# Cross-attention with 32 heads on eight cores: the row maxima spread over the keys in a high and a low part

## The diff under test

The row maxima are copied into an fp32r tile (the high part), and the copy is subtracted from them (the low part). The diagonals are made for both parts by one operation, which writes twice the elements. The ones and the diagonals are fp32r, and the spread is two products that are summed in PSUM, in place of one plain fp32 product. In the 15 full steps the spread stands two small steps of values (six products) later. In the last step its place among the products is as it was.

```diff
--- before.py
+++ after.py
@@ -64,8 +64,10 @@
         q_sb = sb("q_sb", [P, NG, B, 2, L])
         best = sb("best", [P, NJ, 2, PW])
         top = sb("top", [P, NJ, PW])
-        diag = sb("diag", [P, NJ, PW])
-        ones = sb("ones", [P, SC])
+
+        row_parts = sb("row_parts", [P, 2, NJ], F32R)
+        diag = sb("diag", [P, 2, NJ, PW], F32R)
+        ones = sb("ones", [P, SC], F32R)
         o_swap = sb("o_swap", [P, 3, L])
         o_rec = sb("o_rec", [P, L])
         o_odd = sb("o_odd", [P, L])
...
@@ -363,8 +367,10 @@
             def spread_top(t):
                 pe.wait_ge(diag_ready, t + 1)
                 nc.tensor.matmul(ps_m[0:SC, 0:NJ * PW], ones[0:PW, :],
-                                 diag[0:PW].rearrange("p j n -> p (j n)"),
-                                 start=True, stop=True).then_inc(spread_done, 1)
+                                 diag[0:PW, 0].rearrange("p j n -> p (j n)"), start=True, stop=False)
+                nc.tensor.matmul(ps_m[0:SC, 0:NJ * PW], ones[0:PW, :],
+                                 diag[0:PW, 1].rearrange("p j n -> p (j n)"),
+                                 start=False, stop=True).then_inc(spread_done, 1)
 
             def times_v(t, chunks=range(NCH)):
                 g = t % NG
@@ -445,9 +451,9 @@
                     score(LAST, 0)
                 project_v(t + 1, 0, 3)
                 turn_top(t)
-                project_v(t + 1, 3, 8)
+                project_v(t + 1, 3, 10)
                 spread_top(t)
-                project_v(t + 1, 8, 19)
+                project_v(t + 1, 10, 19)
                 if t == LAST - 1:
                     score(LAST, 1)
                 project_v(t + 1, 19, 24)
@@ -653,9 +659,16 @@
                 nc.vector.tensor_reduce(top_row, ps_m[0:PW, 0:NJ * SC].rearrange("p (j n) -> p j n", j=NJ),
                                         AX.X, ALU.max).then_inc(top_row_ready, 1)
                 dve.wait_ge(top_row_ready, t + 1)
-                nc.vector.tensor_tensor(diag[0:PW], ident[0:PW, 0:PW].unsqueeze(1).to_broadcast([PW, NJ, PW]),
-                                        top_row.unsqueeze(2).to_broadcast([PW, NJ, PW]),
-                                        ALU.mult).then_inc(diag_ready, 1)
+                nc.vector.tensor_copy(row_parts[0:PW, 0], top_row).then_inc(row_high_ready, 1)
+                dve.wait_ge(row_high_ready, t + 1)
+                nc.vector.tensor_tensor(row_parts[0:PW, 1], top_row, row_parts[0:PW, 0].bitcast(F32),
+                                        ALU.subtract).then_inc(row_low_ready, 1)
+                dve.wait_ge(row_low_ready, t + 1)
+                nc.vector.tensor_tensor(
+                    diag[0:PW].rearrange("p r j n -> p (r j) n"),
+                    ident[0:PW, 0:PW].unsqueeze(1).to_broadcast([PW, 2 * NJ, PW]),
+                    row_parts[0:PW].bitcast(F32).rearrange("p r j -> p (r j)").unsqueeze(2).to_broadcast(
+                        [PW, 2 * NJ, PW]), ALU.mult).then_inc(diag_ready, 1)
 
             def shift(t, i):
 
@@ -699,7 +712,7 @@
                                         ALU.subtract).then_inc(wk_lo_ready, 1)
 
             nc.vector.memset(eps[:, :], EPS)
-            nc.vector.memset(ones[:, :], 1.0).then_inc(consts_set, 1)
+            nc.vector.memset(ones[:, :].bitcast(F32), 1.0).then_inc(consts_set, 1)
             split_wk_lo(0)
             split_lo(0, 0)
             split_lo(0, 1)
```

More of the change, by code:

```diff
@@ L169, in build_program @@
         top_row_ready = sem("top_row_ready")
+        row_high_ready = sem("row_high_ready")
+        row_low_ready = sem("row_low_ready")
         diag_ready = sem("diag_ready")
```

## What the kernel has to compute

```
Q = x @ Wq.T + bq;  K = ctx @ Wk.T + bk;  V = ctx @ Wv.T + bv     # split into 32 heads of 16
scores = einsum('blhd,bvhd->bhlv', Q, K) / 4;  masked keys -> -inf
attn = softmax(scores, axis=-1)
h = x + einsum('bhlv,bvhd->blhd', attn, V) @ Wo.T + bo
out = (h - mean(h)) / sqrt(var(h) + 1e-5) * ln_g + ln_b
```

## The kernel as it stood

| what | value |
|---|---|
| time, median of 3 runs | 444.25 us (443.93 to 496.52) |
| the profiled execution, its own time | 444.79 us |
| its span, slowest core | 442.9 us (cores 438.8 to 442.9) |
| PE busy | 414.3 us (94%) |
| PEld (weight loads) busy | 356.8 us (81%) |
| DVE (VectorE) busy | 283.5 us (64%) |
| ACT (ScalarE) busy | 273.1 us (62%) |
| chain that ended last | PE 87%, DVE 4%, DMA 3%, ACT 3%, issue 1% |
| granted TensorE clock, cores | 0.981 to 0.991 |

### Profiler output for the unedited kernel

One profiled execution on the slowest core, in us unless ns is written; L12 is line 12 of the kernel. 1 busy time (PEld: TensorE's weight loads), 2 busy tenths in 40 slices (PEclk: granted clock), 3 DMA queues, 4 the chain that ended last, 5 costly groups with the idle time before them and its releaser, 6 DMA issues.

```text
span 442.9 us, 14143 instructions; the slowest of 8 cores (438.8 to 442.9 us)
## 1 busy us (share of the span) xinstructions
PE 414.3 (94%) x6489; PEld 356.8 (81%) x6489; DVE 283.5 (64%) x351; ACT 273.1 (62%) x378; POOL 23.1 (5%) x20
## 2 busy tenths in 40 slices
PE   1799999999999999999999999999989999999772
PEld 1698898979898888889898888989778888889551
DVE  2333564868776565768675565878686565847874
ACT  3533575686848384786847394777838384767651
POOL 1320000000000000000000000000020000003302
PEclk9899999999999999999999999999999999999986
DMA  6980000023400000022300000034300000000001
GB/s 183 277 293 1 0 1 4 1 53 93 139 1 1 3 1 4 1 88 89 109 1 1 3 1 3 2 94 138 120 2 3 1 3 1 2 3 1 3 1 44
DMA packets 5725, 19.65 MB, mean 44 GB/s; under 512 B 738, under 2 KB 866, under 8 KB 5410
## 3 DMA queue, kind: packets, MB, share of 16 engines
q1 hardware_dynamic: 5666, 18.75, 13.9%
HBM read 18.28 MB, written 0.46 MB: 42 GB/s over the span
## 4 chain that ended last, share of the span: by engine, by line
PE 87%; DVE 4%; DMA 3%; ACT 3%; issue 1%; POOL 0%; SPq 0%; DVEq 0%
PE ps_keys L349 11%; PE ps_o L383 9%; PE ps_k L308 7%; PE ps_v L331 7%; PE ps_v L333 6%; PE ps_v L332 6%; PE ps_k L310 6%; PE ps_k L309 6%; PE ps_k L331 4%; PE ps_k L332 4%; PE ps_v L308 4%; PE ps_k L333 4%; PE ps_v L310 3%; PE ps_v L309 3%; PE ps_m L365 3%; DMA p_ring_sb<-wvT 2%
## 5 line engine op out<-in xcount | busy, mean ns | idle before, releaser
L509 ACT ACTIVATE p_ring_sb<-ps_keys,mask_bias_sb 125x448 f32<-125x448 f32 x192 | 106.3, 640 | 30.2 <-PE ps_keys L349 30.2
L637 DVE TENSOR_TENSOR best_sb<-p_ring_sb,best_sb 125x896 f32<-125x896 f32 x64 | 69.9, 1093 | 68.2 <-ACT p_ring_sb L509 64.4
L665 DVE TENSOR_TENSOR p_ring_sb<-p_ring_sb,ps_m 125x1792 f32<-125x1792 f32 x48 | 94.4, 2017 | 18.9 <-PE ps_m L365 18.9
L515 ACT ACTIVATE p_ring_sb<-p_ring_sb 125x1792 f32<-125x1792 f32 x48 | 81.9, 1710 | 35.5 <-DVE p_ring_sb L665 35.5
L331 PE MATMUL ps_v<-wv_hi_sb,c_hi_sb 128*125 128x256 f32 x248 | 72.6, 293 | 0.0
L332 PE MATMUL ps_v<-wv_lo_sb,c_hi_sb 128*125 128x256 f32 x248 | 69.7, 281 | 0.0
L333 PE MATMUL ps_v<-wv_hi_sb,c_lo_sb 128*125 128x256 f32 x248 | 69.6, 281 | 0.0
L383 PEld LDWEIGHTS ps_o<-p_ring_sb,v_sb_sb 125*32 125x32 f32 x3072 | 41.8, 112 | 18.5 <-issue 15.9
L349 PE MATMUL ps_keys<-q_sb_sb,k_sb_sb 32*125 32x112 f32 x1536 | 54.7, 279 | 0.0
L497 ACT COPY v_sb_sb<-ps_v 125x512 f32<-125x512 f32 x31 | 18.0, 581 | 58.0 <-PE ps_v L333 58.0
L383 PE MATMUL ps_o<-p_ring_sb,v_sb_sb 125*32 125x56 f32 x3072 | 48.7, 218 | 2.7 <-ACT p_ring_sb L515 2.7
(11 more groups left out here) (101 smaller groups left out, 541.6 us busy)
## 6 DMA issues: line engine op xcount, KB each, us to landing
raw_sb<-ctxT SPq DMA_DIRECT2D x21, 500.0 KB, 4.4
v_sb_sb<-ctxT SPq DMA_DIRECT2D x3, 500.0 KB, 10.1
p_ring_sb<-wvT SPq DMA_DIRECT2D x2, 512.0 KB, 12.8
p_ring_sb<-wqT SPq DMA_DIRECT2D x1, 1024.0 KB, 13.9
wo_out_sb<-woT SPq DMA_DIRECT2D x1, 1024.0 KB, 5.2
p_ring_sb<-wkT SPq DMA_DIRECT2D x1, 768.0 KB, 15.0
p_ring_sb<-xT SPq DMA_DIRECT2D x1, 448.0 KB, 11.8
y_sb<-x_rows SPq DMA_DIRECT2D x1, 448.0 KB, 5.9
```

The costliest lines, as they stand in the source:

```text
L509: nc.scalar.activation(scores(t, i * SH + c), ps_keys[0:SC, :, c * PW:(c + 1) * PW], ACT.Identity, bias=mask_bias[0:SC, at:at + 1]).then_i ...
L515: nc.scalar.activation(some, some, ACT.Exp).then_inc(exp_done, 1)
L637: nc.vector.tensor_tensor(best[0:SC], scores(t, slice(c, c + 2)), scores(t, slice(0, 2)) if c == 2 else best[0:SC], ALU.max).then_inc(pair ...
L665: nc.vector.tensor_tensor(some, some, ps_m[0:SC, 0:NJ * PW].rearrange("p (j n) -> p j n", j=NJ).unsqueeze(2).to_broadcast([SC, NJ, SH, PW] ...
```

## Expected

TensorE, busy 94% of the span, was taken to bound the kernel. Plain steps gain 3.0 us, less 1.4 given back, about 1.6 us gained: 442.6 us, between 439.5 and 445.2.

## Timing with the edit

About level: a run takes 0.45% less time than it did.

The changed kernel takes 442.09 us (median of 9 runs) beside 444.25 us; the ratio is 0.9955, with a 95% interval of 0.9939 to 0.9971. The forecast was 442.6 us, between 439.5 and 445.2. The ratio compares the fast runs, without one of the nine after (458.5 us) and two of the nine before (474.0 and 496.5 us). The cores' granted TensorE clock was 0.981 to 0.991 in the profiled execution before and 0.983 to 0.991 after, so the clock is not what changed.

A forecast was written before the change was run, and what follows sets the result against it.

The forecast's parts named there:

- the loss in the preparing steps: Three steps where attention values end last for TensorE: the 0.4 us later shift goes on the path, 1.2 us in all.
- the gain in the plain steps: Each plain step gains 0.25 us on TensorE; 12 of them give 3.0 us.
- the loss at the end: Last step: no products moved ahead of its spread, and its shifts feed the tail; 0.2 us more lost.
- The price of the product: Spread on TensorE: plain product 0.80 us, two single passes 0.41 us, so 0.39 us saved a step before waiting.
- Longer VectorE work, filled by six products: Before the spread: diagonal ready about 0.85 us later, six value products fill 0.70 us, TensorE waits 0.10 to 0.15 us.
- The way to the other side: Later shift reaches TensorE in all 15 steps through late exponentials and evictions: 15 times 0.4 us, giving 450.3 us.

## Looking back

### Why the prediction was right, and which terms were mis-sized

The main cause of the 2.2 us gained is that TensorE, which sets the pace of this kernel, is held 0.48 us by the two single passes of a spread and 0.76 us by the plain product. (The spread is the product of ones and diagonals that brings the row maxima to the key partitions. A step's length is taken from one turn of the maxima, TensorE's transposes of them, to the next.) With the plain product put back and everything else as changed, it was held 0.83 us, plain steps (those that prepare no new sequence) went from 24.38 to 24.72 us, and the kernel took 448.2 us.

The time came out as forecast in part by luck: the loss in the preparing steps was forecast a microsecond too large, and the gain in the plain steps 0.2 us and the loss at the end 0.4 us too small.

- **The price of the product.** The forecast was 0.80 us for the plain product and 0.41 us for the two passes, less a wait of 0.10 to 0.15 us for the diagonals of the row maxima: 0.25 us gained in a plain step. Measured was 0.76 and 0.48, and steps of 24.38 us instead of 24.65: 0.27 us. (The 0.80 was read in a preparing step, where it is so.) The second pass took the 0.20 us that was forecast. The first took 0.28: the program waits for the diagonals ahead of the whole product, and its weights began to load 0.05 us after the diagonals were ready. So the wait was there, but at 0.08 us, and hidden in the weight load. The Trainium skill ("TensorE: Matmul & The Clock Gate", the section on the back-to-back issue gap) gives N/2.4 + 2.5 ns from one isolated product to the next at the full clock; for 448 columns that is 0.19 us, and the trace agrees to 0.01 us (0.20 for the second pass).

- **Longer VectorE work, filled by six products.** The forecast was that the diagonals come 0.85 us later and that six products of 0.70 us cover nearly all of it. It held (0.86 us later). With the spread put back at its old place the kernel took 451.0 us, and the gap between the last value product and the first pass was 0.80 us in a plain step, not 0.12. With the plain product and the short VectorE chain as before, and only the later place taken from the change, plain steps stayed at 24.65 us and the kernel took 445.2 us. So the later place is no gain; it only keeps the longer chain from costing one.

- **What is given back in the three preparing steps** (those in which VectorE and ScalarE also split the next sequence into parts). The forecast was 0.4 us each, 1.2 us in all: the shift starts 0.4 us later, and the attention values, which end last for TensorE there, take all of it onto the path. This is the step that failed, in its size. The first two of these steps went from 24.66 to 24.84 us, 0.18 each. The path is the one that was named: with a split of 1.20 us moved from between the shifts to behind the normalisation, such steps took 24.47 us. But the attention values had not ended TensorE's wait before. The list of waits had 0.36 us for them, three times, and it was read so; the same 0.35 us stands before this product in plain steps too, with nothing to wait for. The values were ready 0.38 us before the product began, and 0.34 us of delay was free. They came 0.52 us later, so 0.18 reached the path.

- **The third preparing step.** It gained 0.16 us instead of losing: 26.40 to 26.45 us before on six cores (25.97 and 25.99 on the other two), and 26.21 to 26.26 after on seven. In it an operation of VectorE on the column maxima (the last, or on three of these fifteen cores the one before it) takes 2.67 to 3.12 us instead of 0.62 or 1.09, and TensorE waits for it (1.78 us before and 1.45 after, on most cores). On the one core of the changed kernel where it took 0.63 us, the step took 24.84 us, like the other two. In every trace where that operation is long, it began while GpSimd's addition of the bias ran, and it ended a fixed time behind it; on the one core where it is not, it began 0.19 us ahead of the addition. So the length of this step hangs on when GpSimd's addition falls, and the 0.16 us is no effect that the forecast had foreseen. No run moved the addition.

- **The last full step and the tail.** The forecast was a plain gain of 0.25 us in the last full step, and 0.2 us lost in the tail. Neither the gain nor the small loss came. From the fifteenth turn of the maxima to the start of the last step's normalisation it took 19.32 us on every core instead of 18.92: VectorE's work came 0.40 to 0.44 us later all the way from this step's first shift (3.60 instead of 3.16 us after the turn), so by the traces the later shift did delay what follows here; no run tested it. Behind it no products stand in front of the longer chain, and TensorE waits 1.95 us for the diagonals there on the slowest core. From the start of the normalisation to the first shift it took 5.12 or 5.13 us on every core, and 4.61 to 5.30 before (4.81 in the mean), 0.3 us more. Together that is 0.7 us to the last step's first shift. From there to the end it took 0.3 us less than before, which was not traced to a cause. From the fifteenth turn to the end it was 43.3 us instead of 42.9, means over the cores.

The sum: eleven plain intervals between the first and the fifteenth turn gain 2.97 us, the three preparing ones lose 0.20 (two lose 0.18 each, the third gains 0.16), which makes 345.09 us of 347.86 on a typical core; the stretch behind them gives back 0.4. That leaves 2.4 us in the traces. The timed runs give 2.2, with 1.3 to 2.7 as the interval, so they alone would not tell this from the 1.6 us that was forecast. For the same stretches the forecast had 2.75 gained, 1.2 lost and 0.05 gained. The way to the other side, in which the later shift reaches TensorE in all fifteen steps, came in the last full step alone. In the other plain steps the attention values are ready 11.66 us after the turn instead of 11.22, and the product that needs them begins at 12.45, so there is room left.

### What to carry to other kernels

Where TensorE sets the pace, a small plain fp32 product is worth splitting into high and low single passes when the engine that makes the parts has slack and independent products can be put in front: here the passes gave 0.34 us a step over a plain product in the same place, the filler was needed to keep it, and without it the kernel was 1.5% slower than before the change. Before pricing a wait from the list of waits, see whether the same idle time stands before the same instruction where nothing releases it. Where an engine feeds another just in time, a chain made longer costs only what goes beyond its slack. So look for the steps in which that slack is smallest, and see what unrelated work sits inside the chain: 1.2 us of splitting between two shifts cost 0.37 us a step. Look also at what a third engine does when one operation is longer than its kind.

### What was not expected of the hardware

- A product whose weights (the ones) had been ready all along loaded them only with the diagonals, as the program's wait stands ahead of the load too: the load began 0.05 us after the diagonals were done. Its pass took 0.28 us where the next took 0.20.
- A plain product of 448 columns held TensorE 0.76 us when the diagonals had been ready for 0.23 us, and 0.83 us when they had been ready for 0.09. The 0.07 us lies in the first of its two instructions (0.45 instead of 0.38 us), as with the single passes.
- 0.35 us of idle time stand before the attention products after the key projection in all full steps. In the preparing steps before the change the values from VectorE became ready just as this time began, and these steps were no longer than plain ones (24.66 and 24.65 us).
- An operation of VectorE on the column maxima that began while GpSimd worked took 2.67 us instead of 0.62 in one step, and 1.57 us in the last step, in both kernels. It ended 0.48 or 0.49 us after GpSimd's operation in each of 80 such cases in six kernels; one that had begun just before GpSimd's took its usual time.
